# A decoder layer's expert outputs: weighted when they leave PSUM and scattered with an add onto the residual, instead of scattered raw and combined at the end

### What does this kernel compute?

```python
x = x + attention(layernorm(x))                 # block 1
x = x + ssm(ctx_1024, layernorm(x))             # block 2
# block 3, with xn = layernorm(x), 2048 rows of 512
logits = einsum('th,eh->te', xn, router_w)
scores, topk_idx = top_k(softmax(logits), 2)
topk_w = scores / (sum(scores, -1, keepdims=True) + 1e-20)
g = einsum('th,eih->tei', xn, w_gate);  u = einsum('th,eih->tei', xn, w_up)
y = einsum('tei,ehi->teh', silu(g) * u, w_down)
comb = zeros((T, 8)).at[arange(T)[:, None], topk_idx].set(topk_w)
x = x + einsum('te,teh->th', comb, y)
```

### What was edited?

The output tensor is filled with `xa` by four stores of 1 MB while the slots are being scattered. A row's two weights now travel with the row (517 instead of 514 columns). In the loop VectorE picks the weight of the tile's expert with two more small instructions and an add, and multiplies it in as the second scalar of the evacuation. The scatter goes to `out` and adds in the DMA (`compute_op=ALU.add`). `pair_y`, its loads, the weighted sum and the 16 stores are gone. An empty slot holds zeros and must not name a row that its own tile adds to: VectorE and 8 small matmuls work out, for each expert, a token that is not among those of its last tile, and `row_ids` puts it into the empty slots.

```diff
-EW = E + 2
+EW = E + 5
+TOKEN, EMPTY, SECOND, WEIGHT = range(E, E + 4)
 # SyncE
             load_wd(range(2, NE))
+            for b in range(NB):
+                sp.dma_start(out[b * S:(b + 1) * S].rearrange("(t p) c -> p t c", p=P),
+                             xa[:, b * TB:(b + 1) * TB]).then_inc(d_out[b], 16)
...
             for c in range(2):
                 sp.wait_ge(d_ey[c], 16 * ((TILES + 1 - c) // 2))
-            for t in range(TT):
-                sp.dma_start(o_r[:, t], pair_y[t * 2 * P:(t + 1) * 2 * P].rearrange("(p j) c -> p (j c)", j=2)).then_inc(g_row[t // 4], 16)
-            for c in range(4):
-                sp.wait_ge(d_out[c], 16 * (TT // 4))
 # GpSimd
             def rows_home(j):
                 pool.wait_ge(id_done, j + 3)
                 pool.wait_ge(e_dev, j + 3)
-                pool.indirect_dma_start(out=pair_y, out_offset=bass.IndirectOffsetOnAxis(ap=ids[:, j:j + 1], axis=0),
-                                        in_=e_y[:, j % 2], in_offset=None).then_inc(d_ey[j % 2], 16)
+                pool.indirect_dma_start(out=out, out_offset=bass.IndirectOffsetOnAxis(ap=ids[:, j:j + 1], axis=0),
+                                        in_=e_y[:, j % 2], in_offset=None, compute_op=ALU.add).then_inc(d_ey[j % 2], 16)
                 pool.wait_ge(d_ey[j % 2], 16 * (j // 2 + 1))
                 pool.sem_inc(y_home, 1)
 
             pool.sem_inc(y_home, 2)
+            for b in range(NB):
+                pool.wait_ge(d_out[b], 16)
 # ScalarE
-            for t in range(TT):
-                act.wait_ge(o_done, t + 1)
-                act.dma_start(out[t * P:(t + 1) * P, :], o_o[:, t]).then_inc(d_out[t % 4], 16)
 # TensorE, before the first tile
-            pe.wait_ge(r_slots, 1)
+            pe.wait_ge(r_at, 1)
+            for e in range(NE):
+                last = mm(bank[7][:, e:e + 1], at_slot[:, e], pad_b[:], start=True, stop=True)
+            last.then_inc(r_empty, 1)
 # VectorE, routing (after r_slots)
+            per_e = incl[:, :, TT - 1]
...
+            v.tensor_tensor(at_slot[:], iota_p[:, None, :].broadcast_to([P, NE, P]),
+                            pos[:, 0, :, None].broadcast_to([P, NE, P]), ALU.is_equal).then_inc(r_at, 1)
+            split_weights(2)
+            own.mark(v.tensor_tensor(of_e[:], tef[:, :, None].broadcast_to([P, TILES, NE + 1]),
+                                     iota_p[:, None, 0:NE + 1].broadcast_to([P, TILES, NE + 1]), ALU.is_equal))
...
+            own.link(v.tensor_reduce(empty_t[:], of_e[:], AX, ALU.add))
+            split_weights(3)
+            for c in range(4, CHUNKS):
 # VectorE, the loop over tiles
             def row_ids(j, c):
+                second, e = e_x[:, c, SECOND:SECOND + 1], tile_f[:, bass.ds(j, 1)]
                 apart(dve, dve_steps)
-                v.scalar_tensor_tensor(out=ids[:, bass.ds(j, 1)], in0=e_x[:, c, E + 1:EW], scalar=tile_f[:, bass.ds(j, 1)],
-                                       in1=e_x[:, c, E:E + 1], op0=ALU.is_equal, op1=ALU.add).then_inc(id_done, 1)
+                own.mark(v.scalar_tensor_tensor(out=w_part[:, c, 0:1], in0=second, scalar=e, in1=e_x[:, c, WEIGHT:WEIGHT + 1],
+                                                op0=ALU.not_equal, op1=ALU.mult))
+                own.mark(v.scalar_tensor_tensor(out=w_part[:, c, 1:2], in0=second, scalar=e, in1=e_x[:, c, WEIGHT + 1:EW],
+                                                op0=ALU.is_equal, op1=ALU.mult))
+                dve.wait_ge(dve_own, own.at + own.n)
+                apart(dve, dve_steps)
+                own.mark(v.tensor_tensor(w_tile[:, bass.ds(j, 1)], w_part[:, c, 0:1], w_part[:, c, 1:2], ALU.add))
+                apart(dve, dve_steps)
+                v.scalar_tensor_tensor(out=ids[:, bass.ds(j, 1)], in0=e_x[:, c, EMPTY:EMPTY + 1],
+                                       scalar=empty_t[:, bass.ds(j, 1)], in1=e_x[:, c, TOKEN:TOKEN + 1],
+                                       op0=ALU.mult, op1=ALU.add).then_inc(id_done, 1)
...
-                v.tensor_scalar(e_y[:, c], bank[6 + c][:], 1 / W_UP, None, ALU.mult).then_inc(e_dev, 1)
+                v.tensor_scalar(e_y[:, c], bank[6 + c][:], 1 / W_UP, w_tile[:, bass.ds(j, 1)], ALU.mult, ALU.mult).then_inc(e_dev, 1)
...
-            for t in range(TT):
-                dve.wait_ge(g_row[t // 4], 64)
-                own.link(v.scalar_tensor_tensor(out=o_o[:, t], in0=o_r[:, t, 0:E], scalar=w12[:, 0, t:t + 1],
-                                                in1=xa[:, t], op0=ALU.mult, op1=ALU.add))
-                v.scalar_tensor_tensor(out=o_o[:, t], in0=o_r[:, t, E:2 * E], scalar=w12[:, 1, t:t + 1],
-                                       in1=o_o[:, t], op0=ALU.mult, op1=ALU.add).then_inc(o_done, 1)
```

More of the change, by code:

```diff
@@ L224, in decoder_layer @@
         rs2 = take("rs2", [P, TT], F32, 64)
-        w12 = take("w12", [P, 2, TT], F32, 128)
         slot = take("slot", [P, 2, TT], I32, 128)
@@ L251, in decoder_layer @@
         e_y = at("e_y", 202 * KB, [P, 2, E], F32)
-        o_r = at("o_r", 0, [P, TT, 2 * E], F32)
-        o_o = at("o_o", 64 * KB, [P, TT, E], F32)
         j_n4 = at("j_n4", 198 * KB + 768, [P, 4, EW], F32)
-        meta = at("meta", 206 * KB + 832, [P, TT, 2], F32)
         ids = at("ids", 207 * KB + 128, [P, TILES], I32)
@@ L277, in decoder_layer @@
         tef = take("tef", [P, TILES], F32, 192)
+        meta = take("meta", [P, TT, EW - E], F32, 320)
+        w_tile = take("w_tile", [P, TILES], F32, 192)
+        w_part = take("w_part", [P, 2, 2], F32, 32)
+        iota_p = take("iota_p", [P, P], F32, 512)
+        pos = take("pos", [P, 3, NE], F32, 96)
+        pad_b = take("pad_b", [P, 1], BF16, 32)
+        empty_e = take("empty_e", [P, NE + 1], F32, 64)
+        empty_t = take("empty_t", [P, TILES], F32, 192)
         assert o <= 194 * KB + 256, o / KB
@@ L280, in decoder_layer @@
         cmp = at("cmp", 148 * KB, [P, TILES, NE], F32)
+        of_e = at("of_e", 148 * KB, [P, TILES, NE + 1], F32)
+        at_slot = at("at_slot", 150 * KB, [P, NE, P], BF16)
         iota_e = c_route[:, 0:TT * NE].rearrange("p (t e) -> p t e", e=NE)
@@ L294, in decoder_layer @@
         q_parts, k_parts = (nc.dram_tensor(n, (P, 2, S), F16, kind="Internal").ap() for n in ("q_parts", "k_parts"))
-        pair_y = nc.dram_tensor("pair_y", (2 * TOK + P, E), F32, kind="Internal").ap()
         d_const, d_ssm, d_ctx = sem("d_const"), sem("d_ssm"), [sem("d_ctx0"), sem("d_ctx1")]
@@ L345, in decoder_layer @@
         vf_ones = sem("vf_ones")
-        g_row = [sem(f"g_row{i}") for i in range(TT // 4)]
+        r_at, r_empty = sem("r_at"), sem("r_empty")
         id_done, y_home = sem("id_done"), sem("y_home")
-        o_done = sem("o_done")
         d_out = [sem(f"d_out{i}") for i in range(4)]
@@ L1270, in _ @@
             own.link(v.tensor_reduce(clip[:, 0:1], c_sq[:, 3], AX, ALU.add))
-            own.link(v.tensor_scalar(zeros[:, E:E + 1], clip[:, 0:1], float(2 * TOK), None, ALU.add))
-            own.link(v.tensor_scalar(pad_p[:], clip[:, 0:1], -2.0, 2.0 * P - 2, ALU.mult, ALU.add))
-            v.memset(zeros[:, E + 1:EW], -1.0).then_inc(zeroed, 1)
+            own.link(v.tensor_scalar(pad_p[:], clip[:, 0:1], -1.0, P - 1.0, ALU.mult, ALU.add))
+            own.link(v.memset(zeros[:, E:EW], 0.0))
+            v.memset(zeros[:, EMPTY:EMPTY + 1], 1.0).then_inc(zeroed, 1)
             v.tensor_copy(identF[:], c_sq[:, 0])
@@ L1561, in _ @@
             for j in range(2):
-                own.mark(v.tensor_tensor(w12[:, j], top8[:, :, j], m16[:], ALU.mult))
+                own.mark(v.tensor_tensor(meta[:, :, WEIGHT - E + j], top8[:, :, j], m16[:], ALU.mult))
                 own.link(v.tensor_copy(ixf[:, j], ix8[:, :, j]))
@@ L1591, in _ @@
             own.link(v.tensor_scalar(tile_f[:], tef[:], float(NE - 1), None, ALU.min))
-            own.mark(v.tensor_copy(meta[:, :, 1], ixf[:, 1]))
-            own.link(v.tensor_scalar(meta[:, :, 0], tile_no[:, 0:TT, 0], 2.0 * P, pad_p[:, 0:1], ALU.mult, ALU.add))
+            own.mark(v.tensor_copy(meta[:, :, SECOND - E], ixf[:, 1]))
+            own.mark(v.memset(meta[:, :, EMPTY - E], 0.0))
+            own.link(v.tensor_scalar(meta[:, :, 0], tile_no[:, 0:TT, 0], float(P), pad_p[:, 0:1], ALU.mult, ALU.add))
             v.tensor_copy(tile_e[:], tile_f[:]).then_inc(r_slots, 1)
-            for c in range(2, CHUNKS):
+            per_e = incl[:, :, TT - 1]
+            own.mark(v.scalar_tensor_tensor(out=pos[:, 0], in0=ohB[:, 0], scalar=-4.0 * P, in1=bank[0][:, 0:NE],
+                                            op0=ALU.mult, op1=ALU.add))
+            own.mark(v.scalar_tensor_tensor(out=pos[:, 1], in0=nt[:, 0], scalar=-float(P), in1=per_e, op0=ALU.mult, op1=ALU.add))
+            own.link(v.tensor_tensor_scan(iota_p[:], onesF[:], onesF[:], -1.0, ALU.mult, ALU.add))
+            own.mark(v.tensor_copy(pad_b[:], pad_p[:]))
+            own.link(v.scalar_tensor_tensor(out=pos[:, 2], in0=per_e, scalar=float(P), in1=pos[:, 0], op0=ALU.is_lt, op1=ALU.mult))
```

(13 more changed lines are left out.)

### What did one profiled run look like?

One profiled execution on the slowest core, in us unless ns is written; L12 is line 12 of the kernel. 1 busy time (PEld: TensorE's weight loads), 2 busy tenths in 40 slices (PEclk: granted clock), 3 DMA queues, 4 the chain that ended last, 5 costly groups with the idle time before them and its releaser, 6 DMA issues.

```text
span 1341.9 us, 24705 instructions
## 1 busy us (share of the span) xinstructions
PE 1010.8 (75%) x5712; PEld 611.3 (46%) x5713; DVE 920.2 (69%) x1589; ACT 633.6 (47%) x1131; POOL 684.6 (51%) x561
## 2 busy tenths in 40 slices
PE   3585789888888898889888888565600799999970
PEld 1232356544554455545554554253500466666640
DVE  4996877788778877887788678677586234434426
ACT  3556456555656565555555555333557222222210
POOL 0003788788788888887888788000048011111110
PEclk9677799999999999989999999767655799999995
DMA  9911778767876787668776875633424222232228
GB/s 336 335 38 42 210 226 249 219 217 227 239 226 213 218 253 236 200 209 246 222 215 211 242 224 174 227 126 117 149 99 164 76 94 78 78 94 78 79 85 345
DMA packets 139640, 245.56 MB, mean 183 GB/s; under 512 B 15536, under 2 KB 40624, under 8 KB 139616
## 3 DMA queue, kind: packets, MB, share of 16 engines
q1 hardware_dynamic: 131632, 222.46, 53.4%
q0 software_dynamic: 5680, 18.65, 3.7%
q10 hardware_dynamic: 2304, 4.20, 0.8%
HBM read 203.49 MB, written 41.75 MB: 183 GB/s over the span
## 4 chain that ended last, share of the span: by engine, by line
PE 40%; DVE 17%; issue 17%; DMA 9%; POOL 8%; SPq 4%; ACT 3%; DVEq 1%; POOLq 0%; ACTq 0%
PE bank L1016 6%; PE bank L1234 6%; PE bank L1216 5%; PE bank L1217 5%; PE bank L1059 5%; POOL hC L569 4%; DVE mx L1409 3%; DVE h L1390 3%; DMA Bs<-bc_rows 3%; DMA Cs<-bc_rows 2%; SPq L427 2%; DMA k_parts<-parts_b 2%; DMA o_r<-pair_y 1%; PE bank L1204 1%; PE bank L1044 1%
## 5 line engine op out<-in xcount | busy, mean ns | idle before, releaser
L569 POOL TENSOR_TENSOR hC<-h,Cs 128x512 f32<-128x512 f32 x256 | 333.2, 1317 | 9.7 <-PE bank L1016 4.0
L1390 DVE TENSOR_TENSOR_SCAN h<-bank,dBu 128x512 f32<-128x512 f32 x256 | 307.5, 1210 | 7.4 <-ACT bank L763 7.0
L1016 PE MATMUL bank<-hC,identF 128*128 128x512 f32 x512 | 292.3, 661 | 8.8 <-ACT uy L751 8.4
L763 ACT ACTIVATE bank<-delta,negA 128x512 f32 (+1 forms) x256 | 175.7, 686 | 216.0 <-DVE h L1390 215.0
L562 POOL TENSOR_TENSOR dBu<-du,Bs 128x512 f32<-128x512 f32 x128 | 162.2, 1267 | 108.0 <-DMA Bs<-bc_rows 101.0
L1059 PEld LDWEIGHTS bank<-vf,pT 128*128 128x128 f32 x1280 | 166.8, 191 | 1.7 <-issue 0.5
L1059 PE MATMUL bank<-vf,pT 128*128 128x33 f32 x1280 | 165.1, 265 | 0.0
L812 ACT ACTIVATE pT<-bank,cqk 128x512 f32<-128x512 f32 (+3 forms) x256 | 131.3, 523 | 71.4 <-PE bank L1047 68.9
L1372 DVE TENSOR_TENSOR dBu<-bank,Bs 128x512 f32<-128x512 f32 x128 | 86.6, 677 | 96.1 <-DMA Bs<-bc_rows 94.3
L623 POOL DMA_INDIRECT pair_y<-e_y,ids x39 | 37.4, 958 | 223.7 <-DVE e_y L1624 223.7
L1216 PE MATMUL bank<-wg,e_xT 128*128 x468 | 141.7, 316 | 0.0
(11 more groups left out here) (226 smaller groups left out, 1738.7 us busy)
## 6 DMA issues: line engine op xcount, KB each, us to landing
Bs<-bc_rows SPq DMA_DIRECT2D x256, 256.0 KB, 4.2
Cs<-bc_rows SPq DMA_DIRECT2D x256, 256.0 KB, 4.0
slots_x<-zeros SPq DMA_DIRECT2D x1, 10023.0 KB, 38.1
e_x<-slots_x SPq DMA_DIRECT2D x39, 257.0 KB, 3.3
q_st<-q_parts SPq DMA_DIRECT2D x64, 128.0 KB, 3.2
k_st<-k_parts SPq DMA_DIRECT2D x64, 128.0 KB, 4.4
o_r<-pair_y SPq DMA_DIRECT2D x16, 512.0 KB, 10.5
wg<-in_wg_t SPq DMA_DIRECT2D x8, 704.0 KB, 9.6
```

The costliest lines, as they stand in the source:

```text
L569: nc.gpsimd.tensor_tensor(hC[:, n % NHC], h[:, n % NH], Cs[n % NCC][:], ALU.mult).then_inc(hC_done, 1)
L763: nc.scalar.activation(ps_dA[(n + 2) % NDA][:], delta[:, nx % 2], ACT.Exp, scale=negA[:, nx % NG, (n + 2) % NST:(n + 2) % NST + 1]).then_i ...
L1016: mm(ps_y[:], identF[:], hC[:, n % NHC], start=n == 0, stop=n == NST - 1, skip_group_check=True).then_inc(y_acc, 1)
L1390: v.tensor_tensor_scan(h[:, n % NH], ps_dA[n % NDA][:], dBu[:, n % NDB], 0.0, ALU.mult, ALU.add).then_inc(scan_done, 1)
```

### How fast was the old version?

| what | value |
|---|---|
| median of 3 runs (lowest to highest) | 1342.63 us (1337.69 to 1342.8) |
| profiled execution: time, span | 1343.92 us, 1341.9 us |
| busy share of the span: PE, DVE, ACT, POOL | 75%, 69%, 47%, 51% |
| mean granted TensorE clock | 0.884 of full speed |
| HBM read, written | 203.49 MB, 41.75 MB |

### What happened to the run time?

The edit saved 1.3% of the run time.

| what | before | after |
|---|---|---|
| median (lowest to highest), 5 runs each | 1342.63 us (1333.15 to 1344.87) | 1323.29 us (1321.12 to 1330.75) |
| ratio after / before, 95% interval | | 0.9873 [0.9845, 0.9902] |
| profiled execution: time, span | 1343.92 us, 1341.9 us | 1330.75 us, 1328.9 us |

What follows compares the result with a forecast made beforehand. Bounds: TensorE's gapless matmuls in the loop, 6.29 us a tile, and a bare tail behind it that hangs on DMA. Sum: 1342.6 - 37.4 + 1.5 + 3 = about 1310 us, 8 times in 10 between 1303 and 1328.

Steps and rivals of the forecast that it cites:

- The main cause of the gain: Behind the loop: the bare tail of `pair_y` loads, weighted sums and stores, all on the path, is removed: 37.4 us.
- all 37.4 us: End of kernel: everything from the first load of `pair_y` at 1304.48 us to the span's end at 1341.9 us goes.
- The adding scatter: Last scatter: it must also read the rows it adds to, 1 to 2 us more than the plain 2.70 us.
- That TensorE would not notice three more small VectorE instructions for each tile: In the loop: three instructions of about 0.21 us each, on a VectorE idle over half the period, leave TensorE undisturbed.
- The strongest counter-case: Loop: adding scatters over 6.29 us set the pace; at 8 us a tile 67 us more, 1375 us; slower overall 0.14.
- the 1.9 us of room: Loop: scatter issue and landing make 4.4 of 6.29 us, leaving 1.9 us before GpSimd sets the pace.
- Contention before the loop: Before the loop: the 4 MB fill runs beside slot scatters bound by GpSimd's issue; 3 us allowed.

### Why the forecast of a faster kernel held and its size did not

The forecast was 1310 us with a range of 1303 to 1328 us; the kernel took 1323.29 us, 1.3% less than before (0.9873 [0.9845, 0.9902]). Its sum was 37.4 us gone behind the loop, 1.5 us more for the last scatter and 3 us for contention before the loop, nothing inside the loop. The two traces have, from the first slot scatter on, 31.2 us less behind the last landing, 2.0 us more for the last scatter, 2.5 us until it starts, 6.8 us in the loop and 1.6 us before it: 18.3 us less. The time lies in the range, but the range was not argued from the terms that were missing; that they stayed within it is partly luck.

**The main cause of the gain** was seen rightly: the reload of the pairs, the weighted sum and the 16 stores stood bare behind the loop. From the last scatter's landing to the end of the span were 37.4 us, and are now 6.2 us.

**The forecast took all 37.4 us for gone; 31.2 us went.** The failing step is to count everything behind the last scatter as the removed code. GpSimd's DRAIN of 5.87 us, a row of the barrier that closes the kernel, was there all along, from 1304.6 us, hidden under the reload. With GpSimd the last engine to work, it became the end of the kernel. Without GpSimd's wait for the last landing the drain began earlier and 3.2 us were left behind that landing, for 6.2 us.

**The adding scatter** was put at 1 to 2 us more than the plain 2.70 us; at the end it took 4.68 us, 2.0 us more (0.6 us of it the longer issue, 1.56 us for 0.96 us). That size was right. Not in the sum was that the last scatter starts 2.5 us later after its evacuation, since GpSimd takes scatters one by one and the one before had not landed.

**That TensorE would not notice three more small VectorE instructions for each tile** is the step that failed in the loop. A tile took 6.496 us for 6.291 us, 7.4 us over 36 tiles; from the first gate matmul to the last but one tile's down matmuls the loop became 6.8 us longer. VectorE did have the time; the busy shares hide the order. The three instructions stand ahead of the instruction whose result TensorE's down matmuls wait for, and cut the margin there, the time by which that result comes early, from 1.75 to 0.95 us. Behind that wait TensorE's stream must still load the experts' numbers for the next tile into registers and, in every second tile, take the branch of the loop. A register load takes 0.30 us, but up to 1.06 us in the kernels where the scatter and the load of the next rows collide.

The cause is the two together, a short margin and long loads; either by itself cost next to nothing. With the three instructions put alone into the kernel before, the margin was 0.96 us, but the loads were short, and a tile took 6.298 us (time ratio 1.0017 [0.999, 1.0044]). With plain scatters in the new kernel the margin was short and no register load took over 0.32 us: 6.305 us. With the three instructions moved behind that result the loads were long (up to 1.06 us), but the margin was 1.89 us: a tile took 6.291 us and the kernel 1313.58 us. With the register loads and the matmuls' address arithmetic taken out of the loop, and scatters and margin nearly as in the new kernel, it took 6.291 us again. That it is the loads and not the arithmetic shows inside the new kernel: in the tiles with the branch, where 6.5 of the 7.4 us were lost, a tile took 6.29 us with a first load of 0.31 us and 7.05 us with one of 1.06 us.

**The strongest counter-case**, a loop at the pace of scatters that take over 6.29 us from evacuation to landing, was nearer than the 1.9 us of room in the forecast suggested. (Its price is 67 us on 1310 us, so 1377 us and not 1375 us.) In the new kernel its condition was just met: 0.7 us from the evacuation to the start and 5.6 us to the landing make 6.3 us, and one scatter behind the other, with 0.85 us from a landing to the next start, GpSimd needed 6.45 us a tile. But it did not set the pace: from 1090 to 1290 us VectorE waited only twice, 1.9 us in all, for a scatter to free an output buffer, and the loop ran at 6.291 us beside scatters of 5.4 us once the register loads were gone. Two output buffers leave a scatter room to lag.

**Contention before the loop** was given 3 us; the stretch from the first slot scatter to the first transposes became 1.6 us longer in the trace. Five traces with the change have 58.8 to 60.0 us there, two without it 56.3 and 58.4 us. The slot scatters issue at 1.36 us each, as before, so they are not slowed; whether the fill or VectorE's new routing work costs the rest was not tried.

The Trainium skill, page "DMA: Bandwidth & Descriptors", section "SWDGE vs HWDGE vs iDMA", says that a DMA that accumulates goes through GpSimd's software queue only. The change fits that; no run here tried another queue. The same page, section "Latency and other measured facts", gives about 600 ns as the least time of a `tensor_load`. If it means the instruction that the trace calls TENSOR_LOAD, the traces here differ, and decide: TensorE's register loads took 0.30 us in the undisturbed kernels.

What exactly makes a register load long stays open. In the stretches looked at, all 85 loads of over 0.4 us began while a scatter and a load of the next rows were both under way, with the plain scatter of the kernel before too; but 15 loads that began so in the new kernel with plain scatters stayed short, so being under way together isn't enough. No run held one transfer back to see.

### What carries over to other kernels?

Where a busy engine is fed by an instruction stream, look at how far ahead of its work that stream passes its last wait, and at what the stream still has to do behind that wait (here register loads, addresses and the branch of the loop); a small instruction on an idle engine can eat this margin without any engine looking busier. Put new small work behind the result that the bottleneck waits for: here that order alone gave the loop's 7.4 us back. Before taking all the time of a removed tail as gain, list what else runs under it, sequencer rows and the closing barrier included.

### What was not expected of the hardware?

- GpSimd's closing DRAIN ended 5.87 us after GpSimd had finished its last instruction, a wait included, and not a fixed time after the landing of its last DMA: 5.866, 5.871 and 5.89 us in three kernels.
- A register load by TensorE's instruction stream from SBUF took 0.30 us, and up to 1.06 us in kernels where an indirect scatter and a row load slow each other.
- An adding scatter of 128 rows of 2 KB took 1.56 us to issue for 0.96 us, and landed in 4.4 to 4.8 us alone, as the last of the kernel (2.7 us plain), and in the loop, beside a load of the next rows, in 4.7 to 5.6 us in the median.
